# The reset-gated product U5·((r)h) of a fused four-layer graph network: one f32 matmul against three f32r parts

**Trace summary.** How to read it: one execution, slowest core, us unless ns; L and a number is a source line. 1 busy time by engine, 2 the same in 40 slices (tenths; PEclk the granted TensorE clock), 3 DMA queues, 4 the chain that set the end, 5 groups by cost and what they waited for, 6 DMA issues and landing times.

```text
span 1674.8 us, 28735 instructions
## 1 busy us (share of the span) xinstructions
PE 1536.9 (92%) x11149; PEld 1253.8 (75%) x11149; DVE 1082.0 (65%) x2438; ACT 871.6 (52%) x1568; POOL 278.0 (17%) x293
## 2 busy tenths in 40 slices
PE   3889899999999999999999999999999999999763
PEld 3667687877878787778878787787878778787652
DVE  2444765857577685857668585857758575875743
ACT  2344454555555555555555555555645555565432
POOL 4001020212112021211202021210202121120311
PEclk9989999999999999999999999999999999999785
DMA  3000000000000000000000000000000000000000
GB/s 124 13 13 0 14 1 1 26 2 26 1 0 25 0 25 0 25 0 0 25 0 25 0 25 0 11 14 0 25 0 25 0 25 0 0 13 1 14 14 13
DMA packets 20888, 22.00 MB, mean 13 GB/s; under 512 B 1552, under 2 KB 19728, under 8 KB 20848
## 3 DMA queue, kind: packets, MB, share of 16 engines
q1 hardware_dynamic: 20224, 21.04, 3.9%
q0 software_dynamic: 624, 0.40, 0.1%
HBM read 13.05 MB, written 8.39 MB: 13 GB/s over the span
## 4 chain that ended last, share of the span: by engine, by line
PE 71%; DVE 16%; ACT 7%; issue 3%; DMA 1%; POOL 1%; SPq 1%; DVEq 0%; ACTq 0%; POOLq 0%
PE psA L466 32%; PE psB L466 6%; PE psB L481 5%; PE psA L546 5%; PE psA L504 4%; PE psC L481 3%; DVE th L1005 3%; DVE h L1008 3%; DVE th L1002 3%; PE psB L607 3%; ACT vbd L879 2%; PE psB L565 2%; PE psC L720 2%; PE psB L618 2%; PE psC L466 2%
## 5 line engine op out<-in xcount | busy, mean ns | idle before, releaser
L1002 DVE TENSOR_TENSOR th<-th,h 128x512 f32<-128x512 f32 x96 | 66.0, 688 | 212.3 <-ACT th L805 212.3
L546 PE MATMUL psA<-tr,u5t 128*128 128x512 f32 x384 | 172.5, 592 | 0.0
L406 POOL TENSOR_TENSOR pre<-pre,y 128x512 f32<-128x512 f32 x32 | 41.8, 1325 | 683.5 <-DVE pre L1161 683.5
L805 ACT ACTIVATE th<-psA,bias_h 128x512 f32<-128x512 f32 x96 | 66.0, 688 | 151.3 <-PE psA L546 150.9
L546 PEld LDWEIGHTS psA<-tr,u5t 128*128 128x128 f32 x384 | 71.6, 189 | 71.7 <-issue 69.0
L787 ACT COPY tz<-psA 128x512 f32<-128x512 f32 x96 | 56.0, 584 | 95.4 <-PE psA L466 95.4
L504 PE MATMUL psA<-adjT_bd,h_tok 128*128 128x128 f32 x512 | 74.3, 306 | 26.8 <-ACT h_tok L818 26.8
L990 DVE SCALAR_TENSOR_TENSOR tr<-tr,h 128x512 f32<-128x512 f32 x96 | 65.1, 689 | 51.4 <-ACT tr L793 50.6
L777 ACT CAST hh<-h 128x512 fp32r<-128x512 f32 x96 | 58.2, 624 | 77.1 <-DVE h L1008 77.1
L466 PE MATMUL psA<-hh,u3h 128*128 128x512 f32 x192 | 82.1, 428 | 12.3 <-DVE al L985 11.5
L793 ACT ACTIVATE tr<-psA,bias_r 128x512 f32<-128x512 f32 x96 | 65.8, 686 | 52.3 <-PE psA L466 51.6
(11 more groups left out here) (241 smaller groups left out, 4584.2 us busy)
## 6 DMA issues: line engine op xcount, KB each, us to landing
x_in<-in_x_dram SPq DMA_DIRECT2D x16, 512.0 KB, 4.1
out_dram<-y SPq DMA_DIRECT2D x16, 512.0 KB, 3.1
probs<-in_L_gnn_w_w_dram SPq DMA_DIRECT2D x2, 512.0 KB, 5.4
y<-in_L_gnn_w_qkv_dram SPq DMA_DIRECT2D x2, 384.0 KB, 11.1
probsT<-in_L_gnn_u_w_dram SPq DMA_DIRECT2D x2, 256.0 KB, 6.1
probsT<-in_L_gnn_w_w_dram SPq DMA_DIRECT2D x1, 512.0 KB, 7.2
tz<-in_L_gnn_Wv_dram SPq DMA_DIRECT2D x1, 256.0 KB, 9.0
tr<-in_L_gnn_Wq_dram SPq DMA_DIRECT2D x1, 256.0 KB, 9.0
```

The lines of the kernel that those rows point to most:

```text
L546: last = nc.tensor.matmul(dst, u5t[:, c, cols], rh[:, c, :], start=False, stop=(c == H - 1))
L805: nc.scalar.activation(th[:, f, :], psA[:, f, :], ACT.Tanh, bias=bias_h[:, f:f + 1]).then_inc(th_ready.s, 1)
L1002: TT(th[:, f, :], th[:, f, :], h[:, f, :], ALU.subtract).then_inc(d_ready.s, 1)
```

**Starting point.**

| | before |
|---|---|
| median of 3 runs (lowest to highest) | 1675.54 us (1674.49 to 1675.89) |
| profiled execution: own time, span | 1676.58 us, 1674.8 us |
| busy: PE, DVE, ACT, POOL | 1536.9 (92%), 1082.0 (65%), 871.6 (52%), 278.0 us (17%) |
| chain that ended last | PE 71%, DVE 16%, ACT 7% |
| PE waits for h_tok of ACT at L504; for h of DVE at L555 | 26.8 us in 17 waits; 15.2 us in 24 |
| ACT copy of 128x512 to f32r out of SBUF (L777) | 624 ns, x96 |
| POOL addition of 128x512 f32 (L406) | 1325 ns |
| granted clock of TensorE: mean; 848 to 850; 850 to 852; 852 to 854; 854 to 856 us | 0.968; 1.00; 0.63; 0.52; 1.00 |

**Reference program.**

```python
for _ in range(3):
    a_in  = einsum('nm,bmd->bnd', in_mat, h)          # in_mat = out_mat = adj
    a_out = einsum('nm,bmd->bnd', out_mat, h)
    av = concatenate([a_in, a_out], axis=-1)
    z  = sigmoid(lin(av, w3_w, w3_b) + lin(h, u3_w, u3_b))
    r  = sigmoid(lin(av, w4_w, w4_b) + lin(h, u3_w, u3_b))
    hv = tanh(lin(av, w5_w, w5_b) + lin(r * h, u5_w, u5_b))
    h  = (1.0 - z) * h + z * hv
```

**Change tried.** The weights U5 are split like the others (u5h by ScalarE, u5l by one more VectorE operation, both once, at the start). In each step ScalarE, after the two tanh of gate_r, rounds the two halves of the gated state into rhh, and GpSimd forms the remainder rhl. These lie in hh and hl, the buffers of the state's own split. gate_v then makes twelve f32r matmuls where it made four f32 ones.

```diff
-        u5t = sb("u5t", [P, H, D])
+        u5h, u5l = sb("u5h", [P, H, D], F32R), sb("u5l", [P, H, D], F32R)
...
-        rh = tr
+        rh, rhh, rhl = tr, hh, hl
...
-        rh_ready = sig("rh_ready", STEPS * H)
+        rh_ready, rhh_ready, rhl_ready = (sig(n, STEPS * H) for n in ("rh_ready", "rhh_ready", "rhl_ready"))
...  # GpSimd
+            def gate_r(g, step):
+                for f in range(H):
+                    pool.wait_ge(rhh_ready.s, rhh_ready.at(g, step * H + f + 1))
+                    nc.gpsimd.tensor_tensor(rhl[:, f, :], rh[:, f, :], rhh[:, f, :].bitcast(F32), ALU.subtract
+                                            ).then_inc(rhl_ready.s, 1)
...  # TensorE
             def gate_v(g, step):
                 k = H * step
                 for f in range(H):
-                    cols = slice(f * P, (f + 1) * P)
-                    dst = psA[:, f, :]
-                    for c in range(H):
-                        if f == 0:
-                            pe.wait_ge(rh_ready.s, rh_ready.at(g, k + c + 1))
-                        last = nc.tensor.matmul(dst, u5t[:, c, cols], rh[:, c, :], start=False, stop=(c == H - 1))
-                    last.then_inc(v_ready.s, 1)
+                    parts3(psA[:, f, :], u5h, u5l, rhh, rhl, slice(f * P, (f + 1) * P), False, True,
+                           arrival=(rhh_ready, rhl_ready, g, k) if f == 0 else None).then_inc(v_ready.s, 1)
...  # ScalarE, start
-            nc.scalar.mul(whole(u5t), psB[:, 1, :], 0.5).then_inc(p_hi.s, 1)
+            nc.scalar.mul(whole(u5h), psB[:, 1, :], 0.5).then_inc(p_hi.s, 1)
...  # ScalarE, gate_r, behind the two tanh
+                for f in range(H):
+                    act.wait_ge(rh_ready.s, rh_ready.at(g, step * H + f + 1))
+                    nc.scalar.copy(rhh[:, f, :], rh[:, f, :]).then_inc(rhh_ready.s, 1)
...  # VectorE, start
+            dve.wait_ge(p_hi.s, 6)
+            nc.vector.scalar_tensor_tensor(out=whole(u5l), in0=psB[:, 1, :], scalar=0.5, in1=f32(whole(u5h)),
+                                           op0=ALU.mult, op1=ALU.subtract).then_inc(p_lo.s, 1)
```

More of the change, by code:

```diff
@@ L407, in elu @@
                                             y3[:, 2 * k:2 * k + 2, :], ALU.add).then_inc(pre4_ready.s, 1)
-            whole_program(pool, dict(turn_x=turn_x, stats_x=stats_x, stats_y=stats_y, stats=stats, mix1=mix1, product_q=product_q,
+            whole_program(pool, dict(turn_x=turn_x, gate_r=gate_r, stats_x=stats_x, stats_y=stats_y, stats=stats, mix1=mix1, product_q=product_q,
                                      project=project, elu=elu))
@@ L969, in _ @@
             dve.wait_ge(p_load["rows"].s, 48)
-            dve.wait_ge(p_lo.s, 11)
+            dve.wait_ge(p_lo.s, 12)
             dve.wait_ge(p_small.s, 8)
```

**Forecast.** The prediction took TensorE to bound the kernel: 15.5 us saved by the shorter product against 19 us of stall in step 0, about +4 us in sum, giving 1679 us, range 1664 to 1693 us.

**Effect.** New time over old: 1.0061, so slower.

| | before | after |
|---|---|---|
| median (lowest to highest), 4 executions each | 1675.01 us (1673.03 to 1675.89) | 1684.68 us (1683.65 to 1686.81) |
| profiled execution: own time, span | 1676.58, 1674.8 us | 1684.40, 1682.6 us |
| busy PE, DVE, ACT, POOL | 1536.9, 1082.0, 871.6, 278.0 us | 1525.5, 1083.7, 922.0, 399.7 us |
| mean granted clock of TensorE, profiled execution | 0.968 | 0.964 |

The ratio is 1.0061, 95% interval 1.0044 to 1.0078: the kernel became 0.6% slower, though TensorE, which bounds it, is busy for 11 us less.

The account below looks back on a forecast made before the run.

Parts of the forecast that it names:

- falls of TensorE's clock: TensorE's granted clock: a new stall could bring it down and push the time towards 1695 us; named as a risk.
- The stall: Step 0: two copies delay the four normalisations by about 1.45 us; TensorE stalls some 1.25 us a group, 19 us over 15.
- The shorter product: gate_v on TensorE: each product should get some 0.65 us shorter, 31 us over 48 of them.
- How much of it reaches the end: Savings of gate_v over three steps: 0.97 us a group kept, 15.5 us in all.
- In step 0: Transposes of h wait for VectorE's chain, which hangs on gate_v's first half; that half comes only 0.34 us earlier.
- In step 1: First tanh starts when ScalarE has finished the vbd copies, not when the product is there; no gain expected.
- In step 2: The shorter gate_v product keeps about 0.63 us.
- ScalarE's and GpSimd's added load: Steps 1 and 2: copies seem to fit into slack; GpSimd's remainder, 1.3 us a half, is done before gate_v starts.

**Why the prediction was right.**

The forecast was 1679 us, some 4 us slower; measured were 1684.68 us, 9.7 us slower, inside the range of 1664 to 1693 us. The reason given was the right one; its size was short by some 0.2 us a turn, and the sum had no term for falls of TensorE's clock. A turn is one pass of the loop, some 96 us, in which the three steps of one group are worked off.

**Main cause.** The two roundings of the gated state stand in ScalarE's order ahead of the four normalisations of the other work in step 0, and they can't start before VectorE has formed the gated state. The normalisations end later, and TensorE, which had reached their transposes with no slack, falls back by 1.44 us in each turn of the loop. With only those two copies put behind the normalisations, everything else of the change kept, the kernel took 1665.11 us instead of 1684.68 us (0.9954 and 1.0061 of the kernel before, as measured beside each); with the copies alone added to the kernel before, it took 1700.27 us against 1673.61 us. TensorE waits for the normalised output 46 times in the kernel after and 3 times before. The stall had been forecast as 1.25 us; it is 1.44 us: counted from the start of the turn, the normalisations end 1.55 us later (14.43 us instead of 12.88), where 1.45 us had been reckoned. Of that delay all but 0.11 us reached TensorE, where 0.20 us had been allowed (1.45 less 1.25).

**The shorter product.** The prediction priced the product from the spacing of starts: 3.43 us for four f32 matmuls (eight records in the trace), some 2.78 us for the twelve f32r ones in their place; measured are 2.80 us. The durations in the groups of the page would have told the opposite, 12 times 0.39 us against a busy time of 3.6 us, since they overlap. The Trainium skill, "FP8 and Floating Point Precision", section "TensorE Precision Notes", gives a true f32 product four passes through the array. The trace comes near it: one f32 matmul takes 0.86 us (3.43 over four), 3.7 times the 0.23 us of one f32r matmul of the same size.

**How much of it reaches the end.** The forecast was that of the 1.95 us saved in the three steps of a group only 0.97 us would be kept, and it was right: a kernel with the three-part product, but no roundings and no remainder, has a turn of 95.3 us against 96.2 us. In step 0 the next transposes hang on VectorE's chain, which starts from the first half of the product: 0.31 us kept (forecast 0.34). In step 1 ScalarE is busy with other copies when the product is done: nothing kept; with that one product put back to f32 the turn stayed at 95.3 us. In step 2 0.63 us kept (forecast 0.63).

**ScalarE's and GpSimd's added load.** They were taken as free outside the stall, and they are: with 49 us more on ScalarE and 122 us more on GpSimd, but with the copies in the other place, the kernel took 1665.11 us, and without any of that load 1665.65 us (a kernel that leaves out the gating by r).

**The term that was missing.** The fall of TensorE's granted clock was named in the prediction as a risk that a new stall brings, without a term in the sum. More falls came, but not at the stall in step 0: the granted clock stays at 1.00 through it (782 to 812 us), and falls to about half behind the wait in step 1, where it fell before too. Between the first and the last group it had fallen in 4 turns; in the kernel after it fell in 7, at about 1.1 us each. One thing that brings falls is the saving of step 1 that can't be used: it turns into more idle time there (a wait of 0.39 us for h, then 1.83 us for h_tok instead of 1.75). With the roundings moved and only step 1 back in f32, that wait for h is gone, the profiled execution has 3 falls between the first and the last group instead of 4, of which one lasted twice as long, the mean clock came back from 0.964 to 0.967, and the time from 1665.11 to 1661.12 us. That it also made the three more falls of the kernel after is not shown: with the copies alone added to the kernel before, where TensorE's waits in step 1 are as they were (1.75 us for h_tok, none for h), the clock fell in 7 turns too (its turns also became longer, 97.6 us).

The sum for the kernel after, from the profiled executions: 0.5 us in each of the twelve turns from the fourth on, 6 us, three falls more, 3.4 us, and 1.7 us in the first three turns, make 11 us from the first group to the last (10.9 us by the trace). The kernel after spent 1.1 us less behind the start of its last group, where the kernel before had one more fall (3.08 us for sixteen matmuls, against 2.05), and it began its first group 2.0 us earlier, with a wait of TensorE for the first transfer of adj that was 1.6 us shorter (21.0 us against 22.6). That leaves the 7.8 us between the two spans. The falls are not of the profiled executions alone: the mean granted clock is 0.962 to 0.965 in the four executions of the kernel after and 0.968 to 0.971 in those of the kernel before. The 1.9 us by which the medians lie further apart than the two spans were not traced.

**What stays open.** Why the clock falls in some turns and not in others behind the same wait is not settled. The length of the wait alone does not decide: in the kernel after it is 1.81 to 1.83 us in every turn from the third on, and the clock falls in every second one of these.

**What to carry to other kernels.**

An operation that is added to an engine with idle time is paid by whatever stands behind it in that engine's order: before adding it, look for the operations of the bounding engine that use the next few results, and ask how much slack it has. Where one place has none, the same work a few positions later can be free, as here (1684.68 us against 1665.11 us). A shorter product is worth only what the wait behind it leaves; where that wait hangs on another engine, the saving becomes idle time, and that can cost clock, as it did in one pair of kernels here (1665.11 us against 1661.12 us).

**What the runs showed of the hardware that was not expected.**

The granted clock of TensorE sits at two levels, and behind one and the same wait of about 1.8 us it fell in some turns and not in others: 4 of 15 before, 7 in the kernel after, and 3 in the kernel with the roundings moved and step 1 in f32. Each fall cost about 1.1 us of a turn (1.2 to 1.6 us in the kernels with turns of 95.3 us). The Trainium skill, "TensorE: Matmul & The Clock Gate", section "Part 1: The HAM clock gate", names two states, 1.2 and 2.4 GHz, set by how busy TensorE has been. The trace agrees with the levels: 0.50 of full speed from 856 to 858 us in the kernel after, and 1.00 from 852 to 854 us; the 0.72 and 0.92 on either side are means of stretches in which the clock changes.

GpSimd's remainder took 1292 ns for 128x512 f32 with f32r output, and the operations of VectorE looked at did not get slower by it: the additions for gate_z, of which two run beside it in the turn shown (from 794.10 and 795.41 us; the remainder from 794.32 to 796.84 us), took 687 ns on average, and 688 ns before.
